# A two-layer graph network: beta is added to x1 by GpSimd in the first stage of the nodes, on a copy, in place of the last stage

### What does this kernel compute?

```python
h = maximum(layernorm(x), 0)
x = x + relu(gcn(h, edges, edge_weight, kernel) + bias)         # x1
h = maximum(layernorm(x), 0)                                    # h1
agg = segment_sum(messages of both directions) / (count + 1e-7)
y = leaky_relu(agg) + h
x = x + gamma * (y - mean(y)) * rsqrt(var(y) + 1e-5) + beta
```

### What does the change do?

In `gcn_nodes` GpSimd adds beta to each piece of x1 when its ten tiles are ready, and writes the sum to one of two new buffers, `x_beta`, which SyncE stores in place of x. Beta is loaded there, between the loads of piece 0 and piece 1. The sum waits until the store that read its buffer two pieces ago is done. In `last_nodes` GpSimd's five sums and the load of beta are gone, and `finish` waits for the load of x1 alone.

```diff
@@ gcn_nodes
+        x_beta = sb("x_beta", [NP, 2, PT, F])
+        beta = sb("beta", [NP, F])
...
             def store_x1(r):
-                sp.wait_ge(x1_ready, PT * (r + 1))
-                sp.dma_start(piece(nodes(d.x1), r), piece(x, r)).then_inc(stored, 16)
+                sp.wait_ge(beta_added, r + 1)
+                sp.dma_start(piece(nodes(d.x1), r), x_beta[:, r % 2, :, :]).then_inc(x1_stored[r % 2], 16)
...
             load(0)
+            sp.dma_start(beta[:], d.beta.rearrange("(o f) -> o f", o=1).to_broadcast([NP, F])).then_inc(beta_in, 16)
             load(1)
...
+        @block.gpsimd
+        def _(pool):
+            pool.wait_ge(beta_in, 16)
+            for r in range(PIECES):
+                pool.wait_ge(x1_ready, PT * (r + 1))
+                if r >= 2:
+                    pool.wait_ge(x1_stored[r % 2], 16 * (r // 2))
+                nc.gpsimd.tensor_tensor(x_beta[:, r % 2, :, :], piece(x, r), beta[:].unsqueeze(1).to_broadcast([NP, PT, F]), ALU.add).then_inc(beta_added, 1)
@@ last_nodes
-            for m, a in enumerate((d.gamma, d.beta)):
-                sp.dma_start(per_feature[:, m, :], a.rearrange("(o f) -> o f", o=1).to_broadcast([NP, F])).then_inc(bias_in, 16)
+            sp.dma_start(gamma[:], d.gamma.rearrange("(o f) -> o f", o=1).to_broadcast([NP, F])).then_inc(bias_in, 16)
...
             nc.gpsimd.memset(count_rows[:, ROWS // 2:], 0.0).then_inc(rows_zeroed, 1)
-            pool.wait_ge(bias_in, 32)
-            for r in range(PIECES):
-                pool.wait_ge(x1_in[r], 16)
-                nc.gpsimd.tensor_tensor(piece(x1, r), piece(x1, r), per_feature[:, 1, :].unsqueeze(1).to_broadcast([NP, PT, F]), ALU.add).then_inc(beta_added, 1)
...
                 dve.wait_ge(scaled, r + 1)
-                dve.wait_ge(beta_added, r + 1)
+                dve.wait_ge(x1_in[r], 16)
```

More of the change, by code:

```diff
@@ L1384, in gcn_nodes @@
         part_in = [sem(f"part_in{b}") for b in range(PB)]
+        beta_in, beta_added, x1_stored = sem("beta_in"), sem("beta_added"), [sem(f"x1_stored{b}") for b in range(2)]
         x_cleared, w_in, part_used, done = sem("x_cleared"), sem("w_in"), sem("part_used"), sem("done")
@@ L1430, in _ @@
             store_h1(PIECES - 1)
-            sp.wait_ge(stored, 16 * 2 * PIECES)
+            sp.wait_ge(stored, 16 * PIECES)
+            for b in range(2):
+                sp.wait_ge(x1_stored[b], 16 * len(range(b, PIECES, 2)))
+        @block.gpsimd
[6 more added lines that the diff above has]
+                nc.gpsimd.tensor_tensor(x_beta[:, r % 2, :, :], piece(x, r), beta[:].unsqueeze(1).to_broadcast([NP, PT, F]), ALU.add).then_inc(beta_added, 1)
         @block.vector
@@ L2166, in last_nodes @@
         w = sb("w", [F, 4, F])
-        per_feature = sb("per_feature", [NP, 2, F])
+        gamma = sb("gamma", [NP, F])
         leaky = sb("leaky", [NP, 2, F])
@@ L2180, in last_nodes @@
         leaky_ready, sum_ready, mean_ready, squared, var_ready = sem("leaky_ready"), sem("sum_ready"), sem("mean_ready"), sem("squared"), sem("var_ready")
-        std_ready, scale_ready, normed, beta_added = sem("std_ready"), sem("scale_ready"), sem("normed"), sem("beta_added")
+        std_ready, scale_ready, normed = sem("std_ready"), sem("scale_ready"), sem("normed")
         scaled, out_ready, stored = sem("scaled"), sem("out_ready"), sem("stored")
@@ L2272, in finish @@
                 dve.wait_ge(normed, PT * (r + 1) - (TAIL if r == PIECES - 1 else 0))
-                nc.vector.tensor_tensor(piece(agg, r), piece(agg, r), per_feature[:, 0, :].unsqueeze(1).to_broadcast([NP, PT, F]), ALU.mult).then_inc(scaled, 1)
+                nc.vector.tensor_tensor(piece(agg, r), piece(agg, r), gamma[:].unsqueeze(1).to_broadcast([NP, PT, F]), ALU.mult).then_inc(scaled, 1)
                 dve.wait_ge(scaled, r + 1)
-                dve.wait_ge(beta_added, r + 1)
+                dve.wait_ge(x1_in[r], 16)
                 nc.vector.tensor_tensor(piece(agg, r), piece(agg, r), piece(x1, r), ALU.add).then_inc(out_ready, 1)
@@ L2281, in _ @@
             link(nc.vector.reciprocal(per_count[:], per_count[:]))
-            dve.wait_ge(bias_in, 32)
+            dve.wait_ge(bias_in, 16)
             for t in range(NT + 2):
```

### What does the profiler show before the change?

How to read it: one execution, slowest core, us unless ns; L and a number is a source line. 1 busy time by engine, 2 the same in 40 slices (tenths; PEclk the granted TensorE clock), 3 DMA queues, 4 the chain that set the end, 5 groups by cost and what they waited for, 6 DMA issues and landing times. The chain is left out here.

```text
span 4112.3 us, 100240 instructions
## 1 busy us (share of the span) xinstructions
PE 3375.8 (82%) x30528; PEld 2831.5 (69%) x30528; DVE 2882.9 (70%) x7843; ACT 1844.9 (45%) x4477; POOL 3005.9 (73%) x1814
## 2 busy tenths in 40 slices
PE   3455699889898888898954899999999999899966
PEld 3454687777777777777734677777777777777746
DVE  9899887777787777877746666565656565656515
ACT  1040455555555555555534344444444444444424
POOL 5778688888888888888832888777777777778611
PEclk9787899999999999999976799999999999999988
DMA  9980787878787877877786555545554555555592
GB/s 168 275 264 16 159 146 136 146 136 144 137 147 134 146 135 142 142 140 138 130 182 171 84 87 83 83 78 82 81 81 80 81 81 82 80 82 82 88 151 81
DMA packets 708626, 502.02 MB, mean 122 GB/s; under 512 B 283653, under 2 KB 620074, under 8 KB 708084
## 3 DMA queue, kind: packets, MB, share of 16 engines
q0 software_dynamic: 257584, 174.71, 37.6%
q1 hardware_dynamic: 450376, 320.42, 29.1%
q10 hardware_dynamic: 124, 0.05, 0.0%
HBM read 282.86 MB, written 238.48 MB: 127 GB/s over the span
## 5 line engine op out<-in xcount | busy, mean ns | idle before, releaser
L1733 POOL DMA_INDIRECT gcn_sums<-shared,ds_to_i x784 | 1312.3, 1674 | 482.4 <-ACT shared L1986 256.5
L879 POOL DMA_INDIRECT gcn_sums<-fl_sums,fl_to_i x832 | 1364.6, 1640 | 293.1 <-DMA gcn_sums<-fl_sums,fl_to_i 155.8
L1941 PE MATMUL bank<-ds_counts,ds_parts 128*128 128x256 bf16 x3675 | 604.4, 277 | 0.0
L2010 ACT COPY ds_turned<-bank 128x1024 bf16<-128x1024 bf16 (+1 forms) x325 | 313.1, 963 | 578.8 <-PE bank L1926 426.3
L1107 ACT COPY fl_sums<-bank 128x256 f32<-128x256 f32 x832 | 313.0, 376 | 557.4 <-PE bank L1034 289.3
L1974 ACT CAST ds_counts<-bank 128x392 bf16<-128x392 f32 x800 | 383.2, 490 | 219.2 <-PE bank L1885 179.1
L1961 PE MATMUL bank<-ds_turned,ds_now 128*128 128x512 bf16 (+1 forms) x1950 | 458.7, 372 | 0.0
L1870 DVE TENSOR_TENSOR src_sums<-src_sums,bank 128x512 f32<-128x512 f32 (+1 forms) x325 | 213.1, 656 | 280.3 <-PE bank L1961 275.2
L1905 PE MATMUL bank<-shared 128*128 128x128 f32 x1568 | 368.6, 319 | 46.0 <-DVE shared L1800 22.2
L917 DVE SCALAR_TENSOR_TENSOR fl_same<-fl_key_b,fl_pat,bank 128x128 f32<-128x128 bf16 x832 | 276.0, 344 | 161.1 <-PE bank L1034 132.2
L1033 PE MATMUL bank<-fl_pay,fl_same 128*128 128x128 f32 x1664 | 335.0, 283 | 48.2 <-issue 35.3
(11 more groups left out here) (275 smaller groups left out, 6988.3 us busy)
## 6 DMA issues: line engine op xcount, KB each, us to landing
fl_attrs<-in_edge_attr SPq DMA_DIRECT2D x104, 512.0 KB
shared<-in_edge_attr SPq DMA_DIRECT2D x194, 256.0 KB
fl_rel_b<-offset_rows SPq DMA_DIRECT2D x104, 256.0 KB
fl_key_b<-key_rows SPq DMA_DIRECT2D x104, 256.0 KB
gcn_sums<-zeros SPq DMA_DIRECT2D x40, 640.0 KB
shared<-key_rows SPq DMA_DIRECT2D x98, 256.0 KB
gcn_sums<-fl_sums,fl_to_i POOLq DMA_INDIRECT x832
near<-src_float SPq DMA_DIRECT2D x1, 12892.0 KB
```

The lines of the kernel that those rows point to most:

```text
L879: nc.gpsimd.indirect_dma_start(out=d.tab_gcn[j % K], out_offset=bass.IndirectOffsetOnAxis(ap=to_i[:, (GPI * kk + gi) % 4, j:j + 1], axis=0 ...
L1733: nc.gpsimd.indirect_dma_start(out=d.tab_gcn[j % K].rearrange("n (two f) -> (n two) f", two=2), out_offset=bass.IndirectOffsetOnAxis(ap=to ...
L1941: ins = nc.tensor.matmul(row_bank[:, 0:2 * P], parts[:, tile, s, :], counts[:, h, tile, :, :].rearrange("p b q -> p (b q)"), start=(tile = ...
```

### What were the times without the change?

| what | value |
| --- | --- |
| time, median of three runs | 4114.44 us (4105.33 to 4119.76) |
| time of the profiled execution | 4114.12 us |
| its span | 4112.3 us |
| VectorE busy | 2882.9 us (70%) |
| GpSimd busy | 3005.9 us (73%) |
| `gcn_nodes`, first DMA issue to last store issue | 2101.11 to 2201.65 us from the start of the span |
| `last_nodes`, first product to the start of the last sum | 3988.32 to 4104.91 us |

### What did the forecast say?

VectorE was taken to bound the stage of the nodes from piece 1 on, but not the last stage. The terms 11.2 + 1.4 - 0.5 gave about 12 us slower, so 4126 us, between 4116 and 4133.

### Did it help?

About level: a run takes 0.24% less time than it did.

The changed kernel took 4101.13 us (median of 20 runs, 4094.0 to 4112.79), the kernel before 4113.4 us in the runs beside it (20 runs, 4103.27 to 4122.66). The ratio is 0.9976, 95% interval 0.9967 to 0.9984: 12 us faster, where 12 us slower was forecast. The profiled execution took 4110.3 us, 9 us above the median of its kernel, and its span is 4108.5 us.

What follows compares the result with a forecast made beforehand.

Steps and rivals of the forecast that it cites:

- GpSimd's sum and VectorE's table sums exclude each other: In `gcn_nodes`, pieces 0 to 3: whichever sum comes first, the other waits, costing VectorE about 2.8 us each, 11.2 us.
- The last mean may be held, 1.4 us: In `gcn_nodes` behind piece 4, only VectorE's mean could be held by GpSimd's sum: 0 to 2.8 us, say 1.4.
- The last stage gives back 0 to 1 us: In `last_nodes`, the stalls from GpSimd's sums fell into VectorE's slack, so removing them gains 0 to 1 us.
- The store 2.9 us later and the load of beta cost next to nothing: In `gcn_nodes`, x1's later store still precedes the last store of h1; beta's load costs one issue, well under 1 us.
- The strongest way to the other side: Both sums run side by side in `gcn_nodes`; `last_nodes` regains some 2 us per stalled sum: about 4109 us; faster 0.04.

### Why was the prediction wrong?

**The main cause of the outcome.** The kernel is 12.3 us faster because the two long edge stages, which the change does not touch, became some 20 us shorter, and this outweighs the 11.3 us that the change costs in `gcn_nodes`. (In the two traces as they are, the long stages are 12.5 us apart; the traced execution after was 9 us above its median.) The number that shows it: two kernels that differ in `gcn_nodes` alone, one with the stage of before (4107.4 us) and one with the new stage and GpSimd's sum cut to one tile of ten (4091.2 us), are 16.2 us apart, and the second has the longer `gcn_nodes` by 1.1 us. Why the long stages became shorter is not known. Taken at the median time of each program, the long stages are 3876 to 3882 us in the six traces (of five programs) without work for GpSimd in `gcn_nodes`, 3868 to 3873 us in two that have it and keep GpSimd's sums in the last stage, and 3859 to 3862 us in three that have it and drop those. What goes with it is the length of the scattered sums that GpSimd issues in the first layer's stage (indirect DMAs, 832 of them): a median of 1566, 1561 and 1555 ns, at the same instructions. Most of the gain is in that stage: its mean length is 1669.6 us in the first group of programs and 1654.5 us in the last, 15.1 us less, and GpSimd's busy time with these sums is 1360.3 and 1345.5 us on the mean, 14.8 us less, while its idle time between them is the same, 296 us. `dense_sums`, the second long stage, goes from 1779.5 to 1776.8 us, and its scattered sums from 1314.8 to 1311.8 us.

**What stays open.** The first layer's stage runs before `gcn_nodes` in an execution, so work in `gcn_nodes` can reach it only through something static in the program or something left by the execution before. Whether it is the length of GpSimd's program, or where its parts lie in memory, was tested at one place: six to ten more instructions for it in a branch that is never taken, written behind the first layer's stage, moved nothing. The whole change had a ratio to the kernel before of 0.9976 and with them 0.9967, the last stage's half of the change, taken alone, 0.9989 and with them 0.9994, and the kernel before with them 1.0004, all within the intervals, with the scattered sums at their old level each time. Shifts at other places were not tried. That it is the early load of beta was tested too: alone, with its new buffer and semaphore, it gave a ratio of 1.0003 (0.999 to 1.0016). Taking GpSimd's sums out of the last stage alone shortened nothing outside that stage. GpSimd's work in `gcn_nodes` alone, one tile of each piece, gave 0.9989 (0.9978 to 1.0), with the scattered sums at 1562 ns. By which way it acts is not shown, and what executions leave behind was not tried. That the shorter scattered sums are the means and not only a mark of it is argued from their totals (14.8 us less busy in a stage 15.1 us shorter), not shown by a run that changes their length alone. It is not that GpSimd's DMAs became faster in general: its indirect DMAs in the stage of the degrees, ahead of the first layer, have the same medians in all eleven traces (1499 to 1501 ns and 1728 to 1732 ns for two groups of them).

**GpSimd's sum and VectorE's table sums exclude each other: right.** The prediction gave each of pieces 0 to 3 some 2.8 us, 11.2 us in all. The table sums went from 29.8 to 40.5 us, +10.7, and the stage from 106.1 to 117.4 us. With GpSimd's sum cut to a tenth the table sums were at 30.8 us, the stage at 107.1 and the whole at 4091.2 us, 9.9 us below the whole change. This fits the Trainium skill, "SBUF — State Buffer", section "SBUF: two separate sides", which calls the port pair that VectorE and GpSimd share an exclusive lock: of a VectorE operation with two inputs in SBUF and a GpSimd operation that reads SBUF, whichever starts first has it for the whole instruction. The traces agree on both orders: where VectorE began first, GpSimd's sum took 4.19 us, waiting for the first of the four table sums and then holding up the others (8.63 us for the four in place of 6.07), and where GpSimd began first it took 2.89 us and the four table sums 8.77 us.

**The last mean may be held, 1.4 us: it was not.** Behind piece 4 the mean of 128x10 took 0.17 us, as before, so this term was 0.

**The last stage gives back 0 to 1 us: too little.** The prediction held that GpSimd's sums stalled VectorE only where it had time to spare. The stage took 123.7 to 126.6 us in the six traces with GpSimd's sums there (mean 124.8) and 119.8 to 121.5 us in the five without (mean 120.8), 4 us less. The stalls were 20.8 - 14.1 = 6.7 us in all, the busy time of the held operation before and after. The 48.5 us that VectorE waited for products were read as slack for all of them, but that wait grew only by 3.5 us, to 52.1 us, when the stalls went, and the stage reached its first multiplication with gamma 3.2 us sooner after its start (49.0 us in place of 52.2).

**The store 2.9 us later and the load of beta cost next to nothing: right.** From the mean behind piece 4 to the first load of the next stage it was 14.7 us before and 14.8 us after, and with the load of beta alone the stage took 106.6 us in place of 106.1.

**The step that failed** is the sum itself: it took the time of the kernel to be the time before plus what changes in the two stages of the nodes. By those, +11.3 and -4 us, the time would be about 4121 us, inside the forecast's 4116 to 4133 us. The two long stages were entered with nothing and with no reason given, and they gave some 20 us. Two terms were mis-sized beside that: 1.4 us for the last mean was 0, and 0.5 us for the last stage was 3 to 4 us. The strongest way to the other side, the two sums running side by side and the last stage's stalls coming back, at 4109 us, occurred in its second half only: the time ended on that side, and beyond it, while the two sums excluded each other. The highest chance, 0.50, stood on a time within 0.3% of before. The ratio of 0.9976 lies there, but on the other side from the forecast and for a reason that no step of it had, so that was luck.

### What carries over to other kernels?

Before work is moved to GpSimd, look at what VectorE does at that moment: a GpSimd sum of 2.89 us beside VectorE operations that read two tiles from SBUF cost VectorE 2.6 to 2.7 us, nearly its full length, while a VectorE operation that read one tile from PSUM took its usual 0.35 us under such a sum (at 4014.95 us before the change, inside GpSimd's sum from 4014.76 to 4017.65 us). So put the sum where VectorE waits anyway or works from PSUM. That VectorE waits somewhere in a stage is not enough: of 6.7 us of stalls in a stage with 48.5 us of waiting, about half were paid for. For a change worth a few tenths of a per cent, split the span at the stages' borders in both traces: here a stage that is 11 us worse hid in a kernel that is 12 us better, and with one tile of ten in each sum the kernel was another 10 us faster. Where the gain lies in a stage that was not touched, it may go with the next edit, so it is to be noted as such and not put down to the idea behind the change.

### What was not expected of the hardware?

- The same scattered sums on GpSimd have a length that belongs to the program: a median of 1566 or 1567 ns in six traces, 1561 or 1562 ns in two, 1555 ns in three; unused instructions in three of the programs left it alone, and GpSimd's indirect DMAs of an earlier stage kept their length throughout.
- With five GpSimd sums, four of 0.45 us and one of 1.76 us, in a stage where it had been idle, the whole got no longer (4105.25 us, ratio 0.9989, 0.9978 to 1.0).
- VectorE and GpSimd filling one table with zeros at once, in the last stage, did not exclude each other: 2.73 us and 2.76 us for 128x3200 each, with 1.8 us of overlap.

```profile
3988.64 2.76 POOL L2212 MEMSET n_count_rows<- 128x3200 f32 x1 [27.48 <-issue]
...
3989.57 2.73 DVE L2279 MEMSET n_count_rows<- 128x3200 f32 x1 [0.61 <-issue]
```
